# Two attentions and a mixture of experts in one kernel: dispatch tiles ahead of layer norm 3, K 1 and V 1 of the next group among the down products

## The chip, the cores and the metric

One Trainium2 chip, one core. The metric is the device time of one execution in microseconds (us); the median of the runs is shown with their spread. TensorE is called PE below (PEld is its weight loading, which overlaps its matmuls), VectorE is DVE, ScalarE is ACT, GpSimd is POOL, SyncE is SP. A "bank" is one of the eight banks of PSUM, where PE leaves its products.

## The reference

Sixteen batches of 128 latent rows of 128 values pass through two layers, each an attention over 120 context rows and a feed-forward part. The second attention takes each head's keys and values at a stride of 1, 2, 4 or 8, and the second feed-forward part sends each row to its two best of 16 experts and adds a shared path.

```python
def _L0_xattn_ref(latents, context, ...):            # 16 heads of 64
    lat, ctx = layernorm(latents, ...), layernorm(context, ...)
    q, (k, v) = lat @ Wq, split(ctx @ Wkv)
    attn = softmax(clip(q @ k.T * 64 ** -0.5, -11.0, 11.0))
    return (attn @ v) @ Wo + bo
def _L0_ffn_ref(x, ...):
    s = x @ Win + bin_
    g = einsum('btmh,mh->btm', relu(s[..., None] * W1 + b1), W2) + b2
    return g @ Wout + bout
def _L1_xattn_ref(x, ctx, ...):                      # 16 heads of 8, strides 1, 2, 4, 8
    Q, K, V = x @ Wq.T + bq, ctx @ Wk.T + bk, ctx @ Wv.T + bv
    head h: softmax(Q[h] @ K[h, ::stride[h]].T / 8 ** 0.5) @ V[h, ::stride[h]]
    return heads @ Wo.T + bo
def _L1_ffn_ref(x, ...):
    shared = (silu(x @ sfc1.T) * (x @ sfc2.T)) @ sfc3.T
    dispatch = softmax of the two largest of x @ gate_w.T, else zero
    h = silu(einsum('td,ehd->teh', x, w1))
    return einsum('teh,te,edh->td', h, dispatch, w2) + shared
x = x + tanh(g_xattn[0]) * _L0_xattn_ref(_layernorm(x), ctx, ...)
x = x + tanh(g_ffn[0])   * _L0_ffn_ref(_layernorm(x), ...)
x = x + tanh(g_xattn[1]) * _L1_xattn_ref(_layernorm(x), ctx, ...)
x = x + tanh(g_ffn[1])   * _L1_ffn_ref(_layernorm(x), ...)
```

## The kernel before

**Tiles and halves.** The 16 batches go in four groups of four (`G`, `GB`). A group's work has two halves. The A half (names `a_...`) is layer 0: layer norm, the Q, K and V products, scores (L1295), exponentials, a clamp on DVE (`a_clamp`, L814), the sums of the exponentials ("den", L1312), their reciprocals, which go out to DRAM and come back spread over the partitions (`a_rden`, L819), the product with V ("av", L1323), a scaling by 1/den on DVE (`a_norm`, L825), `wo` (L1334), layer norm 2, `up2`, `g2` (L1368) and `down2` (L1376). The B half (`b_...`) is layer 1: layer norm 3 (`a_ln3`, since its input comes out of the A half), its turn by PE (`b_turn3`, L1203), K 1 (`b_k1`, products at L1196 to L1200, ACT at L1128), masked copies of K (`b_kmask`, ACT L1135 and POOL), Q 1, V 1 for each batch (`b_v1`, L1405 to L1407) with its copies into `vd` on DVE (`b_vd`, L891 to L896), scores (L1420), the row maximum and shift, exponentials, the mix with V (L1437), the output residual, layer norm 4, the gate, the experts' `up4` and `down4` (L1508). Ahead of down product e, DVE multiplies the experts' hidden rows by the gate weight of each row (`b_bc`, L1009), which SP loads from DRAM (`disp_rows`, L579) into the buffer `qT` or `probs`.

Most products that feed a decision are made in three passes of high and low parts (L1196, L1197, L1200), so each needs its operand cast to a high part (`xt_hi`) and the difference (`xt_lo`, a "split" on DVE, L719).

**Order.** Everything is unrolled and every engine walks the same handwritten lists of steps; each engine does those steps for which it has a piece, in that order. The A half of group t+1 runs beside the B half of group t, and the next group's normalization of rows and context (prefix `n`) beside both. A list for a group is `head_steps` (layer norm 3's turn, K 1, Q 1, V 1 and the next Q and K products), `loop_steps` (scores to av for four batches, with the B attention woven in), and `end_steps` (`wo` to `down4`). Between group 0 and group 1 stands `boundary_steps`, and behind the last group `tail_steps`, which has the B half alone. A prefix names the group a step belongs to: `a` the group whose A half runs, `b` the one whose B half runs, `n` the next, `f` and `m` their counterparts in the boundary. The stretches on the profile's clock are: first group's A half 0 to 66, boundary 66 to 116, loop 116 to 143, end 143 to 182.5, head to 198, loop to 238, end to 275, head to 293, loop to 332, end to 370, tail to the end.

**Banks and waits.** A table says which bank each product uses, in order of use; a product waits until what stood in its bank before has been moved out (`moved`), and a mover waits until the product is complete (`full`). The B half's banks stand in a table of their own, `STEP_B_BANKS`, where `xT` 1 is the turned layer norm 3:

```python
STEP_B_BANKS = [("k1", 5), (("xT", 1), 6), (("v1", 0), 7), ("q1", 5), (("v1", 1), 6), (("v1", 2), 7), (("v1", 3), 7)]
```

The context of the group after next is turned once per loop (`a_c3t`, PE L1203, in bank 4), cast by ACT (`a_c3`, L1122), and split by DVE (`a_c3s`). At the end of a group the down products run as

```python
for i in range(EB):
    yield ("b_down4", i)
    if i + 2 < EB:
        yield ("b_bc", i + 2)
    if i == 1:
        yield from [("a_down2",), ("a_ln3_stats",)]
    if i == 3:
        yield from [("a_ln3",), ("n_split", 1)]
```

where `a_down2` is the product on PE and the residual "x2" on DVE (L829), and `a_ln3` the normalization (L854). POOL computes the reciprocal standard deviation between them (L661).

## Time and profile before

| | |
|---|---|
| median of 3 runs (447.62, 444.62, 446.6) | 446.6 us |
| the profiled execution, its own time | 446.44 us |
| its span in the profile | 444.7 us |
| mean granted clock of PE | 0.957 of full speed |
| PE busy | 382.3 us, 86% |
| PEld busy | 303.0 us, 68% |
| DVE busy | 264.2 us, 59% |
| ACT busy | 226.6 us, 51% |
| POOL busy | 77.3 us, 17% |

Busy times are sums over the span, so 86% is a mean over stages that differ: PE is nearly full in a head, and idle for much of the tail. A timeline's row has the start in us from the span's start, the busy time in us, the engine, the line, the operation, output and inputs, the tile's shape and the number of instructions; in brackets stands how long the engine was idle before it and what ended that. A table of stretches has a row for each stretch of time with the busy time of each engine in it.

### The profile page before, as it was taken

The page shows a single profiled execution, that of the slowest core. Times are in us where ns is not written, and L with a number is a line of the kernel's source. Part 1 is how long each engine was busy: PE and PEld are TensorE (multiplying, and loading weights), DVE is VectorE, ACT ScalarE, POOL GpSimd, SP SyncE. Part 2 cuts the span into 40 slices and gives each one's busy share as a digit, 9 for nine tenths or more (in the row PEclk, how much of TensorE's full clock was granted, in tenths as well). Part 3 has the DMA queues.
Part 4 walks back from the last instruction along what each step waited for, and adds up shares of the span by engine and source line. Part 5 has one row for each costly group of instructions (what it writes and reads, how often), then busy time and mean ns, then how long its engine had stood idle before and what let it go on. Part 6 is the DMA issues. An engine that isn't in the chain of part 4 may idle for free.

```text
span 444.7 us, 8827 instructions
## 1 busy us (share of the span) xinstructions
PE 382.3 (86%) x3459; PEld 303.0 (68%) x3459; DVE 264.2 (59%) x837; ACT 226.6 (51%) x390; POOL 77.3 (17%) x139
## 2 busy tenths in 40 slices
PE   0699988887999999899999997999998998663876
PEld 0578877365679876777879767787887766452666
DVE  3646945336797755557796835555886555843333
ACT  2567544652756584355766571576562742432420
POOL 3803003040300131400300301401001313001000
PEclk9999999999999999999999999999999999685688
DMA  6832331002011116010223062001120260000062
GB/s 188 216 82 56 73 92 46 2 0 49 25 50 52 47 44 151 25 46 4 72 51 95 0 148 46 25 1 50 49 77 23 52 141 25 1 0 0 1 150 67
DMA packets 24512, 25.79 MB, mean 58 GB/s; under 512 B 6088, under 2 KB 18008, under 8 KB 24344
## 3 DMA queue, kind: packets, MB, share of 16 engines
q1 hardware_dynamic: 24472, 25.23, 22.8%
q8 instruction: 28, 0.46, 0.4%
q14 instruction: 12, 0.10, 0.1%
...
## 4 chain that ended last, share of the span: by engine, by line
PE 59%; DVE 19%; ACT 10%; DMA 4%; issue 3%; POOL 3%; SPq 2%; DVEq 0%
PE ps L1196 8%; PE ps L1203 8%; PE ps L1200 7%; PE ps L1197 7%; PE ps L1508 5%; PE ps L1323 4%; PE ps L1295 4%; PE ps L1312 3%; PE ps L1420 3%; PE ps L1334 3%; PE ps L1437 3%; DVE b_nrm L854 2%; ACT kT L1112 2%; DVE mx L913 2%; DVE p L926 2%
## 5 line engine op out<-in xcount | busy, mean ns | idle before, releaser
L1508 PE MATMUL ps<-down_w,hid 128*128 128x128 f32 x320 | 42.6, 292 | 10.5 <-DVE hid L1009 10.5
L1508 PEld LDWEIGHTS ps<-down_w,hid 128*128 128x128 f32 x320 | 39.9, 204 | 15.1 <-DVE hid L1009 11.8
L659 POOL TENSOR_TENSOR b_rs<-b_mv,eps 128x4 f32<-128x4 f32 x12 | 5.2, 437 | 220.5 <-DVE b_mv L848 220.5
L1099 ACT COPY qT<-ps 128x512 f32<-128x512 f32 x32 | 18.7, 585 | 39.7 <-PE ps L1323 39.7
L1093 ACT ACTIVATE probs<-ps 120x512 f32<-120x512 f32 x64 | 33.0, 602 | 4.8 <-PE ps L1295 4.8
L913 DVE TENSOR_REDUCE mx<-ps 128x4 f32<-128x480 f32 (+1 forms) x64 | 20.6, 386 | 20.5 <-PE ps L1420 20.4
L1295 PE MATMUL ps<-qT,kT 64*120 64x128 f32 x512 | 32.2, 275 | 0.2
L814 DVE TENSOR_SCALAR probs<-probs 120x512 f32<-120x512 f32 x64 | 25.9, 432 | 10.4 <-ACT probs L1093 8.9
L1334 PE MATMUL ps<-wo_s,qT 128*128 128x128 f32 x256 | 30.8, 276 | 1.3 <-DVE qT L825 1.3
L1295 PEld LDWEIGHTS ps<-qT,kT 64*120 64x120 f32 x512 | 29.1, 180 | 3.6 <-issue 3.6
L1323 PE MATMUL ps<-probs,v 120*64 120x128 f32 x512 | 30.9, 274 | 0.0
L1334 PEld LDWEIGHTS ps<-wo_s,qT 128*128 128x128 f32 x256 | 29.5, 192 | 1.8 <-DVE qT L825 1.6
L1177 ACT ACTIVATE hid<-ps 128x512 f32<-128x512 f32 x40 | 23.9, 597 | 11.4 <-PE ps L1200 9.3
L1323 PEld LDWEIGHTS ps<-probs,v 120*64 120x64 f32 x512 | 28.2, 137 | 0.9 <-issue 0.8
L1009 DVE TENSOR_TENSOR hid<-qT,hid 128x512 f32<-128x512 f32 x24 | 15.4, 684 | 20.6 <-DMA qT<-disp_rows 20.6
L1437 PEld LDWEIGHTS ps<-hid,vd 120*64 120x64 f32 x256 | 15.2, 147 | 13.5 <-issue 9.4
L1437 PE MATMUL ps<-hid,vd 120*64 120x128 f32 x256 | 19.3, 297 | 4.4 <-ACT hid L1153 4.4
L825 DVE TENSOR_TENSOR qT<-qT,rb 128x1024 f32<-128x1024 f32 x16 | 19.3, 1205 | 5.3 <-DMA rb<-rden_rows 5.2
L1079 ACT COPY qT<-ps 128x512 f32<-128x512 f32 x22 | 12.9, 585 | 18.6 <-PE ps L1200 18.1
L1312 PE MATMUL ps<-probs,den_sel 120*32 120x128 f32 x512 | 18.1, 276 | 2.5 <-DVE probs L814 2.3
L1153 ACT COPY hid<-ps 120x512 f32<-120x512 f32 x32 | 17.6, 610 | 4.9 <-PE ps L1203 4.9
L1148 ACT ACTIVATE p<-p 128x900 f32<-128x900 f32 x14 | 13.4, 956 | 11.7 <-DVE p L926 11.7
...
## 6 DMA issues: line engine op xcount, KB each, us to landing
...
```

The lines of the kernel that those rows point to most:

```text
L913: last = dve.tensor_reduce(by_heads(mx[:], i), by_keys(s, i), AX.X, ALU.max)
L1093: act.activation(probs[:, c], bank(("s", b, c))[0:S].rearrange("p (i n) -> p i n", i=4), ACT.Exp, scale=DH ** -0.5).then_inc(moved_of(("s" ...
L1196: pe.matmul(dst, hi, rhi, start=True, stop=False)
L1197: pe.matmul(dst, lo, rhi, start=False, stop=False)
L1200: return pe.matmul(dst, hi, rlo, start=False, stop=True)
L1203: return pe.transpose(dst, src, ident[0:rows, 0:rows])
L1295: last = pe.matmul(bank(("s", b, c + s))[0:S, i * N:(i + 1) * N], kT[r, pair, rows], qT[r, pair, b * N:(b + 1) * N], start=True, stop=True)
L1312: last = pe.matmul(bank(("den", b))[32 * j:32 * j + 32, b * N:(b + 1) * N], den_sel[0:S, r, :], p_of(head), start=(r == 0), stop=(r == 3))
L1323: last = pe.matmul(bank(("av", b, i))[64 * s:64 * s + 64, a * N:(a + 1) * N], v0[:, b % 2, h * DH:(h + 1) * DH], p_of(h), start=True, stop ...
L1334: last = pe.matmul(bank("wo")[:, b * D:(b + 1) * D], qT[:, i, b * N:(b + 1) * N], wo0_s[:, i, :], start=(b == 0 and i == 0), stop=(b == GB ...
L1437: last = pe.matmul(bank("mix")[64 * h:64 * h + 64, b * N:(b + 1) * N], vd[:, b, k, h, :], p1T[:, h, k * N:(k + 1) * N], start=(k == 0), st ...
L1508: last = pe.matmul(bank("down4")[:, b * D:(b + 1) * D], hid[:, i, b * N:(b + 1) * N], down_w[:, i, :], start=(i == EB and b == 0), stop=(i ...
```

## The change

No instruction is added or removed but waits; steps change places, and some products change banks.

1. End of a group: tiles 4 and 5 (`b_bc`) are made ahead of the residual x2, tiles 6 and 7 ahead of layer norm 3. A new prefix `e` names the B half of the group whose A half runs. Its K 1 comes behind down product 4, its V 1 of batch 0 behind down product 5, and that batch's `vd` copies ahead of the output residual. They are gone from the head and the tail. V 1 of batch 0 gets bank 6 ahead of the turned rows, V 1 of batch 1 bank 7. The masked copies of K wait for the down products of the group before.
2. Boundary: K 1 ahead of `g2`, V 1 of batches 0 and 1 around `down2`, V 1 of batch 2 behind the first A scores and of batch 3 behind the first B scores; Q 0 ahead of the last `wo` products; the context's turn later and the split behind its cast.
3. Loop: the context's turn uses bank 0 and stands behind `n_norm_stats`; the split follows its cast; the scaling of batch 0 stands inside the third pass (`b == 2`), that of batch 1 at the end of the fourth.
4. Tail: the turn comes first and the masked copies of K behind it.

```diff
-STEP_B_BANKS = [("k1", 5), (("xT", 1), 6), (("v1", 0), 7), ("q1", 5), (("v1", 1), 6), (("v1", 2), 7), (("v1", 3), 7)]
+STEP_B_BANKS = [("k1", 5), (("v1", 0), 6), (("xT", 1), 6), (("v1", 1), 7), ("q1", 5), (("v1", 2), 7), (("v1", 3), 7)]
...
+            if b == 0:
+                use("c3T", 0)
             for i in range(2):
                 use(("av", b, i), 2 + i)
             use(("den", b), 4)
-            if b == 0:
-                use("c3T", 4)
...
 def head_steps():
-            yield from [("b_turn3",), ("b_k1",), ("b_kmask",), ("a_q", 2), ("b_q1",), ("a_q", 3), ("b_v1", 0), ("b_vd", 0), ("a_xb",), ("n_load",)]
-            yield from [("a_q", 4), ("b_v1", 1), ("b_vd", 1), ("a_q", 5), ("a_q", 6), ("b_v1", 2), ("b_vd", 2), ("a_q", 7), ("a_k", 0)]
-            yield from [("b_scores", 0), ("b_shift", 0), ("a_k", 1), ("a_k", 2), ("b_v1", 3), ("a_k", 3), ("a_k", 4), ("b_exp", 0)]
+            yield from [("b_turn3",), ("b_kmask",), ("a_q", 2), ("b_q1",), ("b_v1", 1), ("b_vd", 1), ("a_q", 3), ("a_xb",), ("n_load",)]
+            yield from [("a_q", 4), ("b_v1", 2), ("b_vd", 2), ("a_q", 5), ("a_q", 6), ("a_q", 7), ("a_k", 0)]
+            yield from [("b_scores", 0), ("b_shift", 0), ("a_k", 1), ("b_v1", 3), ("a_k", 2), ("a_k", 3), ("a_k", 4), ("b_exp", 0)]
...
 def loop_steps(first):
                 yield from [("b_probs", b), ("a_clamp", b), ("b_sums", b)]
+                if b == 2:
+                    yield ("a_norm", 0)
...
-                if b == 0:
-                    yield from [("a_c3t",), ("a_c3",), ("a_gather",)]
                 if b < 3:
                     yield [("n_norm_stats",), ("n_norm",), ("a_late_up2",)][b]
-                if b == 1:
-                    yield ("a_c3s",)
-                if b in (1, 2):
-                    yield ("a_norm", b - 1)
+                if b == 0:
+                    yield from [("a_c3t",), ("a_c3",), ("a_c3s",), ("a_gather",)]
+                if b == 3:
+                    yield ("a_norm", 1)
...
 def boundary_steps():
-            yield from [("f_wo", 1, 0), ("f_wo", 1, 1), ("f_wo", 2, 0), ("f_wo", 2, 1), ("n_split", 0), ("n_split", 1)]
-            yield from [("f_wo", 3, 0), ("f_wo", 3, 1), ("a_q", 0), ("f_x1",), ("a_q", 1), ("f_ln2_stats",), ("a_q", 2), ("f_late", 1), ("a_q", 4)]
+            yield from [("f_wo", 1, 0), ("f_wo", 1, 1), ("f_wo", 2, 0), ("f_wo", 2, 1), ("n_split", 0), ("n_split", 1), ("n_q", 0)]
+            yield from [("f_wo", 3, 0), ("f_wo", 3, 1), ("n_qc", 0), ("f_x1",), ("a_q", 1), ("f_ln2_stats",), ("a_q", 2), ("f_late", 1), ("a_q", 4)]
...
-            yield from [("a_k", 2), ("f_late", 3), ("f_g2", 0), ("a_k", 4), ("f_g2", 1), ("a_k", 5), ("f_g2", 2), ("a_k", 6), ("f_g2", 3), ("b_k1",)]
-            yield from [("f_down2",), ("f_ln3_stats",), ("a_q", 3), ("b_v1", 0), ("a_q", 7), ("a_k", 3), ("a_k", 7), ("b_kmask",), ("b_xbias",), ("f_ln3",)]
-            yield from [("b_turn3",), ("a_scores", 0), ("a_exp", 0, 0), ("a_exp", 0, 1), ("b_q1",), ("a_exp", 0, 2), ("a_exp", 0, 3)]
-            yield from [("a_v", 0), ("a_vc", 0), ("b_vd", 0), ("b_v1", 1), ("b_vd", 1), ("a_clamp", 0), ("b_scores", 0), ("b_v1", 2), ("b_shift", 0), ("a_den", 0)]
-            yield from [("b_exp", 0), ("a_rden", 0), ("b_vd", 2), ("b_v1", 3), ("a_av", 0), ("a_c3t",), ("b_vd", 3), ("a_v", 1), ("b_probs", 0), ("b_sums", 0)]
-            yield from [("a_vc", 1), ("b_scores", 1), ("b_shift", 1), ("b_mix", 0), ("a_c3",), ("a_gather",), ("m_norm_stats",), ("b_exp", 1)]
+            yield from [("a_k", 2), ("f_late", 3), ("e_k1",), ("f_g2", 0), ("a_k", 4), ("f_g2", 1), ("a_k", 5), ("f_g2", 2), ("a_k", 6), ("f_g2", 3)]
+            yield from [("e_v1", 0), ("f_down2",), ("e_v1", 1), ("f_ln3_stats",), ("e_vd", 0), ("a_q", 3), ("a_q", 7), ("a_k", 3), ("a_k", 7)]
+            yield from [("b_kmask",), ("b_xbias",), ("f_ln3",), ("e_vd", 1)]
+            yield from [("b_turn3",), ("a_scores", 0), ("a_exp", 0, 0), ("a_exp", 0, 1), ("b_v1", 2), ("b_vd", 2), ("b_q1",), ("a_exp", 0, 2), ("a_exp", 0, 3)]
+            yield from [("a_v", 0), ("a_vc", 0), ("a_clamp", 0), ("b_scores", 0), ("b_v1", 3), ("b_shift", 0), ("a_den", 0)]
+            yield from [("b_exp", 0), ("a_rden", 0), ("a_av", 0), ("b_vd", 3), ("a_v", 1), ("b_probs", 0), ("b_sums", 0)]
+            yield from [("a_vc", 1), ("b_scores", 1), ("b_shift", 1), ("a_c3t",), ("b_mix", 0), ("a_c3",), ("a_c3s",), ("a_gather",), ("m_norm_stats",), ("b_exp", 1)]
...
 def end_steps():
-            for i in range(EB):
-                yield ("b_down4", i)
-                if i + 2 < EB:
-                    yield ("b_bc", i + 2)
-                if i == 1:
-                    yield from [("a_down2",), ("a_ln3_stats",)]
-                if i == 3:
-                    yield from [("a_ln3",), ("n_split", 1)]
+            yield from [("b_down4", 0), ("b_bc", 2), ("b_down4", 1), ("b_bc", 3), ("b_bc", 4), ("b_bc", 5), ("a_down2",), ("a_ln3_stats",)]
+            yield from [("b_down4", 2), ("b_down4", 3), ("b_bc", 6), ("b_bc", 7), ("a_ln3",), ("n_split", 1), ("b_down4", 4), ("e_k1",)]
+            yield from [("b_down4", 5), ("e_v1", 0), ("b_down4", 6), ("b_down4", 7), ("e_vd", 0)]
...
 def early_q(t):
-            return () if t == 1 else (0, 1)
+            return (0,) if t == 1 else (0, 1)
...
 def tail_steps():
-            yield from [("b_k1",), ("b_kmask",), ("b_turn3",), ("b_xbias",), ("b_v1", 0), ("b_vd", 0), ("b_v1", 1), ("b_vd", 1), ("b_q1",),
+            yield from [("b_turn3",), ("b_kmask",), ("b_xbias",), ("b_v1", 1), ("b_vd", 1), ("b_q1",),
                         ("b_v1", 2), ("b_vd", 2), ("b_v1", 3), ("b_vd", 3)]
...
             def b_kmask(t):
+                if t > 0:
+                    wait_full(act, "down4", t - 1)
                 wait_moved(act, "k1", t)
...
                     wait_full(act, ("q", i), t)
+                    if i == 0 and t > 0:
+                        wait_full(act, "wo", t - 1)
                     act.copy(qT[:, i, :], bank(("q", i))).then_inc(moved_of(("q", i)), 1)
```

PE's order at the end of group 0, before. The rows at L1508 are the experts' down products, four instructions each; L1376 is `down2`, L1203 the turn of layer norm 3, and the three of 128x480 are K 1.

```order
L1508 MATMUL ps<-down_w,hid 128x128 x8
L1376 MATMUL ps<-wout_s,g 128x128 x4
L1508 MATMUL ps<-down_w,hid 128x128 x24
L1203 MATMUL ps<-ident,b_nrm 128x128 x4
L1196 MATMUL ps<-c_hi,qk_hi 128x480
L1197 MATMUL ps<-c_hi,qk_lo 128x480
L1200 MATMUL ps<-c_lo,qk_hi 128x480
```

PE's order at the same place, changed (its lines are two further down).

```order
L1510 MATMUL ps<-down_w,hid 128x128 x8
L1378 MATMUL ps<-wout_s,g 128x128 x4
L1510 MATMUL ps<-down_w,hid 128x128 x12
L1198 MATMUL ps<-c_hi,qk_hi 128x480
L1199 MATMUL ps<-c_hi,qk_lo 128x480
L1202 MATMUL ps<-c_lo,qk_hi 128x480
L1510 MATMUL ps<-down_w,hid 128x128 x4
L1407 MATMUL ps<-vo,c_f 120x128
L1408 MATMUL ps<-vo,c_g 120x128
L1409 MATMUL ps<-vo,c_g 90x128
L1510 MATMUL ps<-down_w,hid 128x128 x8
L1205 MATMUL ps<-ident,b_nrm 128x128 x4
```

K 1 and the V 1 products of one batch (L1407 to L1409) now stand between the down products, and the turn behind them all.

DVE's order at the same place, before. L1009 makes a dispatched tile, L829 is first the residual x2 and last the output residual, L854 the normalization of layer norm 3, L719 a split.

```order
L1009 TENSOR_TENSOR hid<-qT,hid 128x512 x4
L829 SCALAR_TENSOR_TENSOR xs<-ps,gates,xbias 128x512
L759 BN_STATS b_stat<-xs 128x6 x4
L846 MEMSET wait_cell 128x1
L848 BN_AGGR b_mv<-b_stat 128x2 x4
L1009 TENSOR_TENSOR hid<-qT,hid 128x512 x2
L854 TENSOR_SCALAR b_nrm<-xs,b_mv,b_rs 128x128 x4
L719 TENSOR_TENSOR cn_lo<-a_f,cn_hi 128x480
L1009 TENSOR_TENSOR hid<-probs,hid 128x512 x2
L829 SCALAR_TENSOR_TENSOR xs<-ps,gates,xs 128x512
```

DVE's order there, changed (its lines are two further up).

```order
L1007 TENSOR_TENSOR hid<-qT,hid 128x512 x6
L827 SCALAR_TENSOR_TENSOR xs<-ps,gates,xbias 128x512
L757 BN_STATS b_stat<-xs 128x6 x4
L844 MEMSET wait_cell 128x1
L846 BN_AGGR b_mv<-b_stat 128x2 x4
L1007 TENSOR_TENSOR hid<-probs,hid 128x512 x2
L852 TENSOR_SCALAR b_nrm<-xs,b_mv,b_rs 128x128 x4
L717 TENSOR_TENSOR cn_lo<-a_f,cn_hi 128x480
L889 COPY vd<-ps 120x2x8 x2
L890 TENSOR_TENSOR vd<-ps,mask_b 120x4x8
L894 TENSOR_TENSOR vd<-ps,mask_b 90x4x16
L827 SCALAR_TENSOR_TENSOR xs<-ps,gates,xs 128x512
```

All eight tiles now stand ahead of the normalization, six of them ahead of the residual, and the `vd` copies of batch 0 (four instructions, L889 to L894) have come in behind the split.

PE's order in the boundary from the first B scores on, before. L1420 is scores, L1405 to L1407 are one batch's V 1, L1312 den, L1323 av, L1203 the context's turn.

```order
L1420 MATMUL ps<-hid 128x450 x2
L1405 MATMUL ps<-vo,c_f 120x128
L1406 MATMUL ps<-vo,c_g 120x128
L1407 MATMUL ps<-vo,c_g 90x128
L1312 MATMUL ps<-probs,den_sel 32x128 x16
L1405 MATMUL ps<-vo,c_f 120x128
L1406 MATMUL ps<-vo,c_g 120x128
L1407 MATMUL ps<-vo,c_g 90x128
L1323 MATMUL ps<-probs,v 64x128 x16
L1203 MATMUL ps<-ident,c_in 128x120 x4
```

PE's order there, changed.

```order
L1422 MATMUL ps<-hid 128x450 x2
L1407 MATMUL ps<-vo,c_f 120x128
L1408 MATMUL ps<-vo,c_g 120x128
L1409 MATMUL ps<-vo,c_g 90x128
L1314 MATMUL ps<-probs,den_sel 32x128 x16
L1325 MATMUL ps<-probs,v 64x128 x16
```

One V 1 is left behind these scores instead of two, and the context's turn has gone further back.

## Rows read from the trace of the kernel before

**Rows 1.** Stretches: us; busy PE, PEld, DVE, ACT, POOL; clock; DMA; GB/s.
```profile
181.00:198.00 17.00, 16.86 (x95) 13.47 (x93) 8.66 (x31) 8.87 (x15) 4.98 (x8) 1.00 0.17 46
```

**Rows 2.** Timeline of PE, end of group 0: start, us, instruction, idle before.
```profile
173.87 1.95 PE L1508 MATMUL ps<-down_w,hid 128*128 128x128 f32 x16
...
176.77 2.05 PE L1508 MATMUL ps<-down_w,hid 128*128 128x128 f32 x16 [0.96 <-DVE hid L1009]
...
180.57 2.05 PE L1508 MATMUL ps<-down_w,hid 128*128 128x128 f32 x16 [1.75 <-DVE hid L1009]
182.46 0.60 PE L1203 MATMUL ps<-ident,b_nrm 128*128 128x128 f32 x4
182.81 0.47 PE L1196 MATMUL ps<-c_hi,qk_hi 128*128 128x480 f32 x1
...
183.55 0.39 PE L1196 MATMUL ps<-lat_hi,wq_hi 128*128 128x512 f32 x1
```

**Rows 3.** Timeline of PE, boundary from group 0 to group 1.
```profile
101.24 1.02 PE L1420 MATMUL ps<-hid 64*128 64x450 f32 x4 [0.67 <-DVE vd L896]
...
106.20 0.48 PE L1405 MATMUL ps<-vo,c_f 128*120 128x128 f32 x2 [2.08 <-DVE vd L896]
```

**Rows 4.** Timelines of PE, ACT and DVE, loop beside group 1's B half.
```profile
209.61 0.60 PE L1203 MATMUL ps<-ident,c_in 120*128 120x120 f32 x4 [0.90 <-DVE a_f L819]
...
224.79 1.23 PE L1312 MATMUL ps<-probs,den_sel 120*32 120x128 f32 x32 [0.89 <-DVE probs L814]
...
210.25 0.56 ACT L1122 COPY c_f<-ps 128x480 f32<-128x480 f32 x1 [0.91 <-PE ps L1203]
...
222.75 1.22 DVE L825 TENSOR_TENSOR qT<-qT,rb 128x1024 f32<-128x1024 f32 x1
```

**Rows 5.** Timelines of PE and ACT, start of the last group's tail.
```profile
371.79 0.38 PE L1405 MATMUL ps<-vo,c_f 128*120 128x128 f32 x2
...
372.44 0.38 PE L1405 MATMUL ps<-vo,c_f 128*120 128x128 f32 x2
...
374.05 0.50 PE L1196 MATMUL ps<-xt_hi,qk_hi 128*128 128x512 f32 x1 [0.79 <-ACT xt_hi L1104]
...
376.52 1.78 PE L1420 MATMUL ps<-hid 64*128 64x450 f32 x8
...
372.25 1.28 ACT L1135 ACTIVATE hid<-k,head_mask 128x480 f32<-128x480 f32 x2
```

**Rows 6.** Timeline of DVE, tail, second pair of dispatch tiles.
```profile
432.52 1.29 DVE L1009 TENSOR_TENSOR hid<-qT,hid 128x512 f32<-128x512 f32 x2 [1.02 <-DMA qT<-disp_rows]
```

**Rows 7.** SP loads, groups 0, 2: issue ns; first, last; landing min/median/max.
```profile
L579 SPq DMA_DIRECT2D qT<-disp_rows x6: 607/607/626, 163.6 to 166.8; - x6
...
DMA to landing us min/median/max: 3.6/4.9/6.3
...
L579 SPq DMA_DIRECT2D qT<-disp_rows x6: 599/607/608, 352.0 to 355.3; - x6
...
DMA to landing us min/median/max: 4.0/5.9/7.4
```

**Rows 8.** Timeline of DVE, end of group 0.
```profile
174.07 0.75 DVE L829 SCALAR_TENSOR_TENSOR xs<-ps,gates,xbias 128x512 f32<-128x512 f32 x1 [1.90 <-PE ps L1376]
...
178.23 1.11 DVE L854 TENSOR_SCALAR b_nrm<-xs,b_mv,b_rs 128x128 f32<-128x128 f32 x4 [0.91 <-POOL b_rs L661]
179.26 0.65 DVE L719 TENSOR_TENSOR cn_lo<-a_f,cn_hi 128x480 fp32r<-128x480 f32 x1
```

**Rows 9.** Timelines of PE and DVE, start of the boundary.
```profile
66.27 2.05 PE L1334 MATMUL ps<-wo_s,qT 128*128 128x128 f32 x16 [1.26 <-DVE qT L825]
...
74.33 1.11 DVE L854 TENSOR_SCALAR b_nrm<-xs,b_mv,b_rs 128x128 f32<-128x128 f32 x4
```

**Rows 10.** Table of stretches, in the tail.
```profile
388.00:396.00 8.00, 5.29 (x51) 3.74 (x50) 5.48 (x17) 3.08 (x5) 0.00 (x0) 0.93 0.00 0
396.00:404.00 8.00, 5.70 (x32) 4.25 (x30) 0.69 (x1) 1.76 (x3) 0.00 (x0) 0.50 0.00 0
```

8 lines of the change are left out of this document (5 added, 3 removed).

## The prediction

> **What bounds the kernel now.** I read the mean clock of the core first (one core, nothing to compare), then the stages by the table of stretches, then PE's idle time in the timelines, each with what ended it, and last the chain of work at the stage borders. TensorE (PE) is the bound nearly everywhere: in the head of a group, from layer norm 3 to the first A scores, it is busy 16.86 of 17.00 us at a granted clock of 1.00 [rows 1]. So in those stages only two things move the time: work taken off PE (the change takes none off) and idle time of PE that earlier work can fill. The reader is to see where that idle time is. At the end of group 0, PE has done down products 2 and 3 by 175.8, waits 0.96 us for a dispatched tile, does 4 and 5, waits 1.75 us, does 6 and 7, and only then turns layer norm 3 at 182.46 [rows 2]. The waits are for VectorE (DVE), which does tiles 6 and 7 after layer norm 3. In the boundary from group 0 to 1, PE waits 0.67 us ahead of the B scores and 2.08 us ahead of the last V 1 product, both for `vd` copies on DVE [rows 3]. In the loops it waits 0.90 us for a reciprocal ahead of the context's turn and 0.89 us for the clamp ahead of the den products [rows 4]. The last group's tail is different: no PE-bound stage, but a chain from engine to engine.
>
> **The ends of groups 0 and 1.** Durations from the rows: one down product (four instructions) 1.95 / 2, about 0.95 us; K 1 from 182.81 to 183.55, 0.74 [rows 2]; one batch's V 1 from 371.79 to 372.44, 0.65 [rows 5]; a pair of dispatched tiles on DVE 1.29 [rows 6]. Nothing is added; K 1 and V 1 (batch 0) move from the head, where PE is the bound, to between the down products. On DVE, tiles 4 and 5 now stand ahead of the residual x2. They need the third pair of loads: last issue 166.8, longest landing 6.3 us, so 173.1 [rows 7]; they end at 174.4, and x2 starts 0.35 us later than its 174.07 [rows 8]. From x2 to the normalization takes 178.23 - 174.07 = 4.16, so that starts at 178.6 and ends at 179.7. Tiles 6 and 7 fit into POOL's rstd, since the fourth pair lands about 2.3 us after the third (432.52 less the wait of 1.02 and less 1.29 puts the pair before it at 430.21 [rows 6]). PE from 173.87 on: products 2, 3 (1.9), 4 (0.95), K 1 (0.74), 5 (0.95), V 1 (0.65), 6, 7 (1.9): 180.96. The turn of layer norm 3 has one new wait: its bank (6) is V 1's first, so it needs `vd` of batch 0, which on DVE comes behind the normalization and the 0.65 us split [rows 8]; for `vd` I take 0.55, from the copy of 0.56 as the nearest [rows 4]: 179.7 + 0.65 + 0.55 = 180.9. So it starts at 181.0 against 182.46, 1.46 earlier, and the head behind it is shorter by 0.74 + 0.65. That is 2.85. I take off 0.25, because the third Q 1 product needs `xt_lo`, which DVE does after the output residual. **2.6 us each, 5.2 for two.** Bounds: 0.85 (rival 1) to 2.85. The K 1 activation on ScalarE (ACT) and the table load lie in ACT's long wait before layer norm 3 and cost nothing; without that cover, 0.64 (half of the two masked copies' 1.28, passes of the same shape [rows 5]).
>
> **From group 2 to the tail.** The third pair lands at 355.3 + 7.4 = 362.7 [rows 7], tiles 4 and 5 end and x2 starts at 364.0, and the same addition, without the split (there is no further group to split for), puts the turn at 364.0 + 4.16 + 1.11 + 0.55 = 369.85. In the tail before, ACT did K 1 and both masked copies (1.28, from 372.25) ahead of the cast of the turned rows, and PE started Q 1 at 374.05 after waiting 0.79 for it [rows 5]. Now the cast comes first: turn 369.85, and with passes of 0.5 to 0.6 each, cast to 371.0, Q 1 full at 372.2 (its third product waits for `xt_lo`), its activation behind the masked copies to 373.05, the last V 1 on PE to 373.5 (my estimates from the rows' passes). First scores at 373.5 instead of 376.52 [rows 5]: **3.0 us.** Bounds 1.5 (if the masked copies hold Q 1's activation) and 3.5.
>
> **The boundary.** K 1 goes into a wait of PE for the up activations, V 1 of batches 0 and 1 into the waits around down2; the start of the turn is unchanged, because q 7, k 3 and k 7 follow each other through bank 3. What remains behind the turn is shorter by V 1 of batch 1 (0.65) and by the two waits, 0.67 and 2.08 [rows 3], since V 1 of batch 2 is copied before the clamps and V 1 of batch 3 no longer stands behind the reciprocal on DVE. That is 3.4; with the Q 1 product's wait for `xt_lo`, now covered by V 1, and fewer changes between kinds of products, up to 4.3. What is late next is DVE's own order (clamp, max, shift, then ACT's exp); before PE needs these probabilities it has the den products (1.23 [rows 4]), the av products, which I put no lower, and one V 1 (0.65), an estimate of 3.1 us, to do. **3.8 us, bounds 1.0 and 4.3.** Q 0 ahead of the last `wo` products: the idle 1.26 before them [rows 9] ends by the batch 3 scaling on DVE, and Q 0's third product needs the split right behind that, so `wo` is 0.75 later and Q 0 done: zero for PE. Layer norm 2 hides the 0.75, since its normalization (74.33 [rows 9]) starts behind a q copy and not behind `wo`; without that cover it costs 0.75.
>
> **The loops.** For group 1's second loop on, c3s (0.65) and the 1/den scaling (1.22 [rows 4]) no longer stand ahead of the clamp of batch 2: the wait of 0.89 goes, in groups 0 and 1; the group 2 loop has none. The scaling of batch 1 now falls into DVE's wait before the merge. The context's turn in bank 0 loses its 0.90 wait, but the next scores use bank 0 and so wait for ACT's copy of it (0.56 [rows 4]), which stands behind the second av copy. Of the 0.90 between 0.17 and all remains; I take 0.35, nearer the low end because the copy of 0.56 now lies on the path, in groups 1 and 2 each. The very first loop has no row of a wait at that place and gets one of the copy's length, which the waits two batches later take up for the most part: -0.2, an estimate. **Sum: 0.9 + 0.9 + 0.35 + 0.35 - 0.2 = 2.3.** Bounds 0.5 and 2.7.
>
> **Sum:** 5.2 + 3.0 + 3.8 + 2.3 = 14.3. The profiled execution took 446.44 us, against a median of 446.6: 446.44 - 14.3 = 432.1, and I say 432.
>
> **Rivals.** (1) *The loads share the engines.* If the third and fourth pair landed together, at 173.1 + 2.3 = 175.4, tiles 4 and 5 would hold x2 until 176.7 and the turn until 183.1: an end then gains 0.75 and not 2.6, and the tail about 1.2: 14.3 - 3.7 - 1.8 = 8.8, so 437.6. The rows speak against it: in the tail the second pair waits 1.02 behind the first [rows 6], one pair after the other. In the Trainium skill, DMA: Bandwidth & Descriptors, section Issuing engines are not separate DMA queues, transfers run on the same 16 engines and interleave; read strictly, that is this rival. (2) *ACT and DVE take the boundary's gain*: only V 1 and half of the smaller wait go, 1.0 instead of 3.8: 434.9, say 435. For it speaks that the chain there runs over DVE; against it the 3.1 us of PE work. (3) *The clock in the tail.* There the granted clock changes between its two levels: 0.93 in 388 to 396, 0.50 in 396 to 404 [rows 10]; these are near 2.4 and at 1.2 GHz. If the stretch at 0.93 fell to the low level, its 5.29 us of PE work would take 5.29 x 0.93 / 0.50 = 9.8, 4.5 more; I put about half of it on the path, since PE waits for others there for 2.7 of 8 us: 434.5. If the other rose, the same step goes the other way: 429.5. The Trainium skill, TensorE: Matmul & The Clock Gate, Part 1, has activity release a throttle that is the default; the trace's two levels agree. (4) *Slower.* x2 stands behind the loads: each us by which the third pair lands later costs 1 us in each of three groups. The 14.3 are gone at 4.8 us later, which is 11.1 us from issue to landing; over 1% slower from 6.3 later, at say 452. For it: group 2 already shows 7.4 against 6.3. Against it: that is the longest of the twelve loads of these two ends [rows 7]. (5) *It does nothing*, because the waits removed come back one instruction later, as at the context's turn; only K 1 and V 1 leave the two heads, 2 x 1.39 = 2.8: 443.7, say 444.
>
> **Chances.** Forecast (430 to 434) 0.57; rival 1 0.12; rival 2 0.13; rival 3 0.07; rival 5 0.07; rival 4 0.04. Range 429.5 to 437.6: it takes in rivals 1, 2 and 3, 0.89 with the forecast; without rival 1, its upper end, too little would be left. A difference of about 1% can be told from no change: faster (forecast, rivals 1 to 3) 0.89, same (rival 5) 0.07, slower (rival 4) 0.04.
>
> **What would show it.** Right: the down products run without the waits of 0.96 and 1.75; the turn starts within 0.3 us of the last of them; no wait of 2.08 in the boundary; the first tail scores at 376.52 - 14.3 = 362.2. Wrong: a wait of the turn for `vd`, of x2 for loads over 0.5 us in groups 0 and 1, of scores for the context's copy over 1 us, or a low granted clock before the tail.

## The result and the profile after

| | before | changed |
|---|---|---|
| median of 5 runs each | 445.3 us (444.62 to 447.62) | 428.31 us (425.14 to 431.3) |
| ratio | | 0.9599, 95% interval 0.9552 to 0.9646 |
| profiled execution, its own time | 446.44 us | 425.14 us |
| its span; mean granted clock | 444.7 us; 0.957 | 423.4 us; 0.987 |

The kernel is faster by 17 us, where 14.3 were forecast, and the time lies 1.2 us below the low end of the range (429.5). The profiled execution is the fastest of its five; the others had a mean clock of 0.964 to 0.968 and took 427.89 to 431.3.

The page of the changed kernel, two of its lines: busy time by engine, and the granted clock of PE in 40 slices, in tenths.

```profile
PE 373.9 (88%) x3459; PEld 295.8 (70%) x3459; DVE 264.7 (63%) x837; ACT 225.9 (53%) x390; POOL 77.3 (18%) x139
PEclk9999999999999999999999999999999999899699
```

PE has as many instructions as before and DVE the same busy time, but PE is busy 8.4 us less (382.3 before). With the same instructions that is the clock for the most part, in the last slices, where the other engines' chain runs.

PE's timeline of the changed kernel at the end of group 0 answers [rows 2].

```profile
170.75 2.84 PE L1510 MATMUL ps<-down_w,hid 128*128 128x128 f32 x24
173.35 0.47 PE L1198 MATMUL ps<-c_hi,qk_hi 128*128 128x480 f32 x1
...
174.09 1.05 PE L1510 MATMUL ps<-down_w,hid 128*128 128x128 f32 x8
174.98 0.38 PE L1407 MATMUL ps<-vo,c_f 128*120 128x128 f32 x2
...
175.63 1.95 PE L1510 MATMUL ps<-down_w,hid 128*128 128x128 f32 x16
177.90 0.63 PE L1205 MATMUL ps<-ident,b_nrm 128*128 128x128 f32 x4 [0.32 <-DVE vd L894]
```

The waits of 0.96 and 1.75 are gone. The down products and the two sets of products between them follow each other without a gap, and the turn waits 0.32 for the `vd` copies, its new wait. In the head behind it, up to the next A scores, PE is busy 14.42 of 14.50 us; the stretch of 181 to 192 us shows it:

```profile
181.00:192.00 11.00, 11.00 (x56) 8.60 (x55) 6.66 (x24) 5.43 (x10) 1.69 (x2) 1.00 0.17 46
```

DVE's timeline at the same place answers [rows 6] and [rows 8].

```profile
168.03 1.29 DVE L1007 TENSOR_TENSOR hid<-qT,hid 128x512 f32<-128x512 f32 x2 [1.01 <-DMA qT<-disp_rows]
170.31 1.29 DVE L1007 TENSOR_TENSOR hid<-qT,hid 128x512 f32<-128x512 f32 x2 [0.99 <-DMA qT<-disp_rows]
171.53 0.74 DVE L827 SCALAR_TENSOR_TENSOR xs<-ps,gates,xbias 128x512 f32<-128x512 f32 x1
...
173.51 1.26 DVE L1007 TENSOR_TENSOR hid<-probs,hid 128x512 f32<-128x512 f32 x2
175.68 1.12 DVE L852 TENSOR_SCALAR b_nrm<-xs,b_mv,b_rs 128x128 f32<-128x128 f32 x4 [0.91 <-POOL b_rs L657]
```

Each pair of loads lands about 2.3 us after the one before: the tiles made from them start at 168.03 and 170.31, each behind a wait that the DMA ended. Tiles 6 and 7 lie in the time in which POOL computes the reciprocal standard deviation, and cost nothing. The forecast of these places, less the 3.11 us by which the changed kernel is ahead here (its first down products start at 162.10 and not 165.21), was 171.3 for x2, 175.5 for the normalization and 177.9 for the turn. They stand at 171.53, 175.68 and 177.90.

PE's timeline in the boundary answers [rows 3]: the rows from the B scores to av, none with a wait.

```profile
102.07 1.02 PE L1422 MATMUL ps<-hid 64*128 64x450 f32 x4
103.03 0.48 PE L1407 MATMUL ps<-vo,c_f 128*120 128x128 f32 x2
...
104.89 1.97 PE L1325 MATMUL ps<-probs,v 120*64 120x128 f32 x32
```

PE's timeline in group 1's loop and at the tail's start answers [rows 4] and [rows 5].

```profile
204.20 2.01 PE L1297 MATMUL ps<-qT,kT 64*120 64x128 f32 x32 [0.65 <-ACT c_f L1122]
...
217.64 1.08 PE L1314 MATMUL ps<-probs,den_sel 120*32 120x128 f32 x32
...
360.41 0.51 PE L1198 MATMUL ps<-xt_hi,qk_hi 128*128 128x512 f32 x1
...
362.87 1.41 PE L1422 MATMUL ps<-hid 64*128 64x450 f32 x6
```

The den products no longer wait. The wait at the context's turn has become 0.65 ahead of the next scores. The tail's first scores come at 362.87 (362.2 was forecast).

The tail in stretches, which answers [rows 10]; the columns are those of [rows 1].

```profile
376.00:384.00 8.00, 5.24 (x64) 4.24 (x64) 4.41 (x15) 3.30 (x6) 0.00 (x0) 1.00 0.00 0
384.00:392.00 8.00, 2.47 (x16) 1.80 (x16) 2.74 (x12) 2.45 (x4) 1.22 (x2) 0.98 0.00 0
392.00:400.00 8.00, 5.62 (x25) 4.04 (x26) 5.27 (x30) 2.38 (x5) 1.01 (x1) 0.59 0.01 2
```

The stretch that had 0.50 for 8 us before, and was followed by more of it, is at full clock here. The clock of the changed kernel was at 0.50 from 392 to 398 us, and for about 3 us ahead of the rows shown, from 368 to 371.

**Where the time went, by stages**, in the two first traces, in us gained. A stage runs from the A scores of one batch to those of another: a loop from a group's batch 0 to its batch 3, an end with the head behind it from batch 3 to the next group's batch 0, the boundary from batch 3 of group 0 to batch 1 of group 1. The first loop -0.25 (forecast -0.2), the boundary 3.51 (3.8), the loop beside group 0's B half 1.37 (0.9), its end and the head 2.38 (2.6), the next loop 1.56 (1.25) and end 2.60 (2.6), the last loop 0.47 (0.35), from there to the tail's first scores 3.29 (3.0). That is 14.93, against 14.3. The start of the kernel, up to the first A scores, lost 1.28 (29.73 to 31.01; in the second pair of traces below it gained 0.59, so a loss by the change is not shown), and the tail behind its first scores gained 7.65 (68.18 to 60.53), where nothing was forecast.

### The profile page after: what moved, and what is told of

Its sections match the earlier page's. It is cut to its first block and busy times, and to the rows that moved or that the text cites. A ratio compares the mean times of both kernels' runs of the same rounds, so it can differ in the third digit from the quotient of the medians.

```text
span 423.4 us, 8836 instructions
## 1 busy us (share of the span) xinstructions
PE 373.9 (88%) x3459; PEld 295.8 (70%) x3459; DVE 264.7 (63%) x837; ACT 225.9 (53%) x390; POOL 77.3 (18%) x139
## 5 line engine op out<-in xcount | busy, mean ns | idle before, releaser
L1510 PE MATMUL ps<-down_w,hid 128*128 128x128 f32 x320 | 40.0, 278 | 3.5 <-DVE hid L1007 3.5
L1510 PEld LDWEIGHTS ps<-down_w,hid 128*128 128x128 f32 x320 | 37.6, 192 | 7.8 <-DVE hid L1007 4.3
L1439 PEld LDWEIGHTS ps<-hid,vd 120*64 120x64 f32 x256 | 13.8, 136 | 12.5 <-issue 7.6
L1439 PE MATMUL ps<-hid,vd 120*64 120x128 f32 x256 | 17.5, 278 | 4.1 <-ACT hid L1155 3.8
L1089 ACT COPY v<-ps 120x512 f32<-120x512 f32 x32 | 18.3, 621 | 0.8 <-PE ps L1202 0.5
```

What stands on the lines that cost most here:

```text
L1089: act.copy(v0[:, b % 2, i * 512:(i + 1) * 512], bank(("v", b, i))[0:S]).then_inc(moved_of(("v", b, i)), 1)
L1439: last = pe.matmul(bank("mix")[64 * h:64 * h + 64, b * N:(b + 1) * N], vd[:, b, k, h, :], p1T[:, h, k * N:(k + 1) * N], start=(k == 0), st ...
L1510: last = pe.matmul(bank("down4")[:, b * D:(b + 1) * D], hid[:, i, b * N:(b + 1) * N], down_w[:, i, :], start=(i == EB and b == 0), stop=(i ...
```

## The experiments

Theory A: the order of the steps is worth about 15 us, all of it ahead of the tail's first scores, and the rest is the granted clock, which falls in idle stretches of PE and not at the same places each time. Theory B: the new order of the tail itself holds the clock up. Each time below is a median; the changed kernel is told apart by its first A scores, its first tail scores and its end.

### Both kernels once more, and with unread work in the tail

The two kernels ran unaltered (after_again, before_again), and then each with products that nobody reads in PE's waits of the tail (after_warm, before_warm), for instance:

```diff
+WARM = {"b_merge": 2, "b_merge_turn": 3, "b_out1": 3, "b_turn4": 17, "b_gate": 3, "b_gate_turn": 2}
...
+def b_warm(t, n):
+    for _ in range(n):
+        pe.matmul(ps[:, 4, :], wq_hi[:, 0:P], wq_hi[:, 0:512], start=True, stop=True)
```

> The changed kernel, unaltered, a second time. Theory A (the order of the steps is worth about 15 us up to the last group's tail; what comes on top is the granted clock in the tail, which falls and rises at places that differ from one execution to the next): from the first A scores to the first tail scores 331.9 us within 0.3 as in the first profile (31.01 to 362.87); times spread from 425 to 431, the higher ones with the lower mean clock; the low stretches of the tail lie elsewhere than at 368 to 371 and 391 to 399. Theory B (the new order of the tail itself keeps the clock up): the low stretches lie at the same places, and the times agree within 1 us.

> The kernel before, unaltered. Theory A: from the first A scores to the first tail scores 346.8 us within 0.3 (29.73 to 376.52 in its first profile); the low clock of the tail lies elsewhere than at 382 to 390, 396 to 420 and 430 to 437, and the mean clock differs from 0.957 by 0.005 or more in some execution. Theory B: the same places, and every execution near 0.957.

> The changed kernel with products that nobody reads, on PE in the waits of the tail (10 behind the first scores, 3 ahead of each mix, 2 to 17 ahead of the merge, the output product, layer norm 4's turn and the gate, 8 behind the first two down products; passes of 512 columns, 0.23 us each at full clock). Theory A: the granted clock stays at 1.00 from the first tail scores on, the tail takes 57 to 59 us instead of 60.5, the time is 421.5 to 424 and the executions agree within 1.5 us. Theory C (the tail's extra gain came from waits, not from the clock): no gain, 425 to 429, the products being pure addition.

> The kernel before with the same unread products at the same places of its tail. Theory A: the clock stays up, the tail from its first scores to the end takes 57 to 60 us instead of 68.2, the time is 436 to 439, and the difference to the changed kernel with these products is 15 us, all of it ahead of the tail. Theory C: 444 to 448, no gain.

| | median (range), us | runs | profile: to the tail's first scores, tail |
|---|---|---|---|
| after_again | 427.77 (424.83 to 430.54) | 6 | 331.45, 64.77 |
| before_again | 445.85 (440.71 to 449.43) | 12 | 348.96, 64.87 |
| after_warm | 422.87 (421.53 to 425.62) | 6 | 332.57, 59.07 |
| before_warm | 439.88 (437.07 to 441.22) | 6 | 349.38, 59.54 |

The two unaltered tails have the same length, 64.8 and 64.9 us. The 7.65 us between the two first profiles were where the clock happened to be low. Theory B falls: in the changed kernel's second profile the clock fell elsewhere and for longer. Two stretches of after_again, and then two of before_again:

```profile
384.00:392.00 8.00, 3.94 (x18) 2.91 (x16) 2.33 (x7) 2.76 (x4) 0.00 (x0) 0.60 0.00 0
392.00:400.00 8.00, 3.80 (x18) 2.59 (x19) 4.29 (x27) 1.13 (x3) 1.82 (x3) 0.50 0.01 2
```

```profile
388.00:396.00 8.00, 5.36 (x60) 3.94 (x58) 7.50 (x26) 3.83 (x6) 0.00 (x0) 1.00 0.00 0
396.00:404.00 8.00, 5.82 (x42) 4.34 (x37) 1.09 (x2) 1.76 (x3) 0.00 (x0) 0.53 0.00 0
```

With unread work the clock is 1.00 through the tail of the changed kernel. A stretch of after_warm:

```profile
380.00:400.00 20.00, 18.76 (x107) 13.64 (x106) 8.14 (x42) 8.49 (x15) 2.22 (x3) 1.00 0.00 1
```

That is worth 4.9 us to the changed kernel and 6.0 to the one before. Theory C, that waits and not the clock made the tail's difference, falls too. But four expectations were missed. before_again was to take 346.8 us up to the tail and took 348.96; before_warm missed its 436 to 439 by 0.9; the two kernels with unread work differ by 17.0 and not by 15; and the six executions of after_warm spread over 4.1 us, not 1.5. The timeline of before_again shows one place, that of [rows 3]:

```profile
106.40 0.78 PE L1405 MATMUL ps<-vo,c_f 128*120 128x128 f32 x2 [2.08 <-DVE vd L896]
106.97 0.63 PE L1406 MATMUL ps<-vo,c_g 128*120 128x128 f32 x2
...
107.96 2.81 PE L1323 MATMUL ps<-probs,v 120*64 120x128 f32 x32
```

Behind the wait of 2.08 the clock is low: a V 1 product takes 0.78 instead of 0.48 and the av products 2.81 instead of 1.97. A wait of the boundary can cost more than its length, and the change takes this wait away. That is 1.2 of the 2.2 us. The other 0.9 lies at the end of group 2, where the clock of before_again is 0.57 from 345 to 349 us. before_warm has low clocks at the same two places.

### One part undone at a time

The base is after_warm (422.87), so that the tail's clock is the same. Ahead of the tail it is not held: the profile of after_warm has 0.50 from 94 to 97 us, which made its boundary 1.7 us longer than that of after_again. With that and the spread of 4.1 us, I put the uncertainty of the differences here at about 1 us, an estimate, and read the stages beside them.

old_tiles_w makes tiles 4 to 7 where they were made before, with K 1 and V 1 left among the down products:

```diff
-("b_down4", 1), ("b_bc", 3), ("b_bc", 4), ("b_bc", 5), ("a_down2",), ...
-("b_down4", 2), ("b_down4", 3), ("b_bc", 6), ("b_bc", 7), ("a_ln3",), ("n_split", 1), ("b_down4", 4), ...
+("b_down4", 1), ("b_bc", 3), ("a_down2",), ...
+("b_down4", 2), ("b_bc", 4), ("b_down4", 3), ("b_bc", 5), ("a_ln3",), ("n_split", 1), ("b_bc", 6), ("b_bc", 7), ("b_down4", 4), ...
```

> The changed kernel with the unread products in its tail (422.9 us), and tiles 4 to 7 made where the kernel before made them; K 1 and V 1 stay among the down products. Theory A (the tiles made early are half of the end's gain): waits for tiles of about 1 us ahead of down products 4 and of some tenths ahead of 6 are back; the turn of layer norm 3 comes 1.45 us later in groups 0 and 1 and 1.26 later in group 2, the first tail scores 4.2 us later after the first A scores (336.8 instead of 332.6), the time is 427. Rival (K 1 and V 1 fill the waits for the tiles, and their moves alone are the gain): 0 to 1 us, 423 to 424.

Measured: 426.93 (4 runs, 426.63 to 427.34), 4.06 us slower; 4.2 were expected. PE's timeline at the end of group 0 has both waits again, the second one cut by K 1 and V 1 but not filled:

```profile
172.50 1.16 PE L1520 MATMUL ps<-down_w,hid 128*128 128x128 f32 x8 [0.96 <-DVE hid L1013]
...
176.30 2.05 PE L1520 MATMUL ps<-down_w,hid 128*128 128x128 f32 x16 [0.44 <-DVE hid L1013]
```

By the stages the three ends are 2.06, 1.46 and 1.36 us longer than in after_warm. So the early tiles are worth 4 to 5 us over three ends, and K 1 and V 1 do not replace them.

old_loops_w takes back bank 0, the place of the context's turn and split, and those of the scalings:

```diff
-            if b == 0:
-                use("c3T", 0)
...
+            if b == 0:
+                use("c3T", 4)
...
-                if b == 2:
-                    yield ("a_norm", 0)
...
-                if b == 3:
-                    yield ("a_norm", 1)
+                if b == 1 and first == 0:
+                    yield ("a_c3s",)
+                if b in (1, 2):
+                    yield ("a_norm", b - 1)
```

> The changed kernel with the unread products in its tail (422.9 us), and the loops as before: the context's turn in bank 4 behind av, its split a pass later, the 1/den scalings of batches 0 and 1 ahead of the clamps of batches 2 and 3. Theory A: the wait of 0.89 ahead of the den products comes back in the loops beside groups 0 and 1, that of 0.90 ahead of the context's turn beside groups 1 and 2 in place of 0.65 ahead of the scores; first A scores to first tail scores 2.3 (the prediction's sum) to 2.7 (read from the two traces) longer, 425.2 to 425.6. Rival 5 of the prediction (the waits come back one instruction later, so the loops' edits do nothing): within 0.5, 423.

Measured: 425.93 (424.09 to 426.98, 4 runs), 3.06 us slower, where 2.3 to 2.7 were expected. In the loop beside group 1's B half the two waits of [rows 4] are back to the hundredth:

```profile
203.51 0.60 PE L1211 MATMUL ps<-ident,c_in 120*128 120x120 f32 x4 [0.90 <-DVE a_f L823]
...
218.69 1.23 PE L1320 MATMUL ps<-probs,den_sel 120*32 120x128 f32 x32 [0.89 <-DVE probs L818]
```

Rival 5 of the prediction falls for the loops. By the stages, against the first trace of the changed kernel, the loops are 2.4 us longer (-0.21, 0.54, 1.60 and 0.50), which is near the 2.3 forecast. Beside group 0's B half the den wait comes back with 0.31 only, and not with 0.89: something else in the change removes the rest there.

late_vd_w puts the copies of V 1 of batch 2 behind the reciprocal and V 1 of batch 3 behind the den products, in the boundary alone:

```diff
-("a_exp", 0, 1), ("b_v1", 2), ("b_vd", 2), ("b_q1",), ...
-("b_scores", 0), ("b_v1", 3), ("b_shift", 0), ("a_den", 0)
-("b_exp", 0), ("a_rden", 0), ("a_av", 0), ("b_vd", 3), ("a_v", 1), ...
+("a_exp", 0, 1), ("b_v1", 2), ("b_q1",), ...
+("b_scores", 0), ("b_shift", 0), ("a_den", 0)
+("b_exp", 0), ("a_rden", 0), ("b_vd", 2), ("b_v1", 3), ("a_av", 0), ("b_vd", 3), ("a_v", 1), ...
```

> The changed kernel with the unread products in its tail (422.9 us); in the boundary the copies of V 1 of batch 2 stand behind the reciprocal on VectorE again and V 1 of batch 3 behind the den products. Theory A (that order made the wait of 2.08): a wait of 1.5 to 2.1 us ahead of the last V 1 is back, the boundary is 2.0 to 2.8 us longer, and where the granted clock falls behind the wait another 1 to 1.5: 425 to 426.5. Rival 2 (ScalarE and VectorE hold the boundary, so the place of V 1 does not matter): under 1 us, 423 to 423.9.

Measured: 427.93 (427.12 to 429.63, 4 runs), 5.06 us slower, above the expected range. The wait is longer than the one before, 2.90, because V 1 of batch 2 no longer stands on PE ahead of the den products (0.84 us in the kernel before): the last V 1 starts 4.93 us after the B scores here and 4.96 there. The clock fell behind it to 0.57:

```profile
106.94 0.48 PE L1413 MATMUL ps<-vo,c_f 128*120 128x128 f32 x2 [2.90 <-DVE vd L900]
107.26 0.38 PE L1414 MATMUL ps<-vo,c_g 128*120 128x128 f32 x2
```

The stretch behind it:

```profile
108.00:112.00 4.00, 4.00 (x35) 3.58 (x32) 1.55 (x8) 1.17 (x2) 0.00 (x0) 0.57 0.50 131
```

old_tail_w leaves the last group's K 1 and V 1 in the tail, with its first steps in the old order:

```diff
-groups = {..., "e": t + 1, "b": t}
+groups = {..., "e": t + 1 if t + 1 < G - 1 else None, "b": t}
...
-yield from [("b_turn3",), ("b_kmask",), ("b_xbias",), ("b_v1", 1), ("b_vd", 1), ("b_q1",),
+yield from [("b_k1",), ("b_kmask",), ("b_turn3",), ("b_xbias",), ("b_v1", 0), ("b_vd", 0), ("b_v1", 1), ("b_vd", 1), ("b_q1",),
```

> The changed kernel with the unread products in its tail (422.9 us); the last group's K 1 and V 1 of batch 0 stay in the tail and its first steps are in the order of before (K 1, masked copies, turn). Theory A: the first tail scores 3.0 (forecast) to 3.3 us (read from the traces) later, 426. Rival (the tail's gain is the clock's and not the order's): with the clock held up no more than 1.4 us, the length of the two sets of products, 424.3.

Measured: 423.71 (423.34 to 424.82, 4 runs), 0.84 us slower, which fits the rival's 1.4 at most and not Theory A. From the first A scores to the first tail scores it took 332.95, which is 1.5 more than after_again and 0.4 more than after_warm, whose profile had a low clock in the boundary. My 3.0 to 3.3 was wrong, because the early tiles of group 2's end stay in this kernel. The last stage settles the size: from the last A scores to the first tail scores it is 50.83 us here and 49.46 in after_warm. So K 1, V 1 and the tail's order together add 1.37, the length of the products (1.39), with the clock at 1.00 in both. In old_tiles_w, which takes back the early tiles alone, the same stage is 50.82.

### Unread work ahead of the tail too

after_full and before_full have unread work in the tail, 44 unread transposes while PE waits for the inputs, and a few products in the boundary's and the gate's waits (7 in the wait of 2.08 of the kernel before). late_k1v1 is after_full with K 1 and V 1 behind the last down product. late_vd_full is late_vd_w with all unread work and 10 products in the wait it opens. after_best has 70 transposes at the start.

```diff
+for _ in range(44):
+    turn(ps[:, 4, 0:P], ident[:])
...
+("e_vd", 0), ("a_q", 3), ("b_fill", "q1", 2), ("a_q", 7), ("b_fill", "q1", 2), ("a_k", 3), ("b_fill", "q1", 2), ("a_k", 7)
```

The edit of late_k1v1:

```diff
-("n_split", 1), ("b_down4", 4), ("e_k1",), ("b_down4", 5), ("e_v1", 0), ("b_down4", 6), ("b_down4", 7), ("e_vd", 0)
+("n_split", 1), ("b_down4", 4), ("b_down4", 5), ("b_down4", 6), ("b_down4", 7), ("e_k1",), ("e_v1", 0), ("e_vd", 0)
```

> The changed kernel with unread products in the tail as before, 44 unread transposes at the start while PE waits for the inputs, 2 unread products ahead of each of q 7, k 3 and k 7 in the boundary, and 3 and 2 ahead of group 2's gate products. Theory A (the clock is what is left over): the granted clock is 1.00 all through, the passes of the first Q products take 0.23 us and not 0.43 from the first on (about 2 us less), executions agree within 1.5 us, 419.5 to 421.5. Theory D (unread products cost as much as the clock gives): 422 to 424.

> The kernel before with unread products at the same places, and 7 in the boundary's wait ahead of the last V 1. Theory A: the clock is 1.00 all through, 434.5 to 436.5, and the difference to the changed kernel with its unread products is 14.9 us within 0.8, what the two first traces show from the first A scores to the first tail scores. Rival E (something besides the order of steps and the clock, such as later landings, is worth 2 us): the difference stays at 17.

> The changed kernel with all unread products, and K 1 and V 1 of the next group behind the last down product, so that only the tiles are early. Theory A (the down products no longer wait for tiles, so K 1 and V 1 lie on PE's path either way, but the turn now waits for copies that start late): 0.8 us in each of three ends, 2.4 us in all, 422 to 423.5. Rival (their place among the down products is worth their whole length, 1.39 each): 4.2 us, 424 to 425. Rival (it is worth nothing once the tiles are early): within 0.5 us.

> The changed kernel with all unread products, and 70 unread transposes at the start instead of 44, which ended 4.26 us ahead of the first real transposes (the clock fell to 0.50 in that wait). Theory A: they end at about 13, the first Q products run at 0.23 us a pass from the first on, 2.5 to 3 us less than with 44: 417.8 to 418.6. Rival (the clock at the start does not follow PE's work): 420 to 421, or later if the 70 take over 11.5 us.

> The changed kernel with all unread products (420.9 us), the copies of V 1 of batches 2 and 3 late in the boundary as in the earlier run, and 10 unread products in the wait of 2.90 that this opens. Theory A: the clock stays at 1.00 behind the wait; what is left is the wait and the V 1 in front of av, 3.5 to 4.0 us: 424.4 to 424.9. Rival (the wait alone cost the whole 5 us of the earlier run): 426.

| | median (range), us | runs | profile: to the tail's first scores, tail |
|---|---|---|---|
| after_full | 420.89 (420.03 to 421.81) | 6 | 330.46, 58.44 |
| before_full | 437.24 (436.77 to 437.98) | 6 | 346.50, 58.13 |
| late_k1v1 | 424.05 (422.66 to 424.75) | 6 | 333.30, 58.29 |
| late_vd_full | 424.36 (422.77 to 424.91) | 5 | 333.74, 58.48 |
| after_best | 421.96 (420.71 to 422.64) | 5 | 331.27, 58.20 |

after_full and before_full hold the clock at 1.00 from 30 us to within 2 us of their ends, and each kernel's executions agree within 1.8 us, where the unaltered ones spread over 6 to 9. At the start the clock was not held (0.50 up to 21 and 23 us), where 1.00 was expected, and before_full lies 0.7 above its range. The difference is 16.35 us at the medians; in the traces it is 0.77 ahead of the first A scores, 16.04 from there to the tail's first scores, and -0.31 in the tail. So the order of the steps is worth about 16 us; what the unread products themselves cost is not measured, and in the boundary the two kernels have them at different places. 14.9 within 0.8 was expected, so this was low, and 16.35 lies nearer to rival E (it stays at 17). A long stretch of after_full, and one of before_full:

```profile
120.00:360.00 240.00, 236.63 (x2270) 191.06 (x2265) 164.34 (x518) 142.85 (x246) 42.60 (x64) 1.00 0.24 59
```

```profile
120.00:376.00 256.00, 241.34 (x2326) 193.52 (x2325) 167.13 (x527) 144.24 (x249) 43.78 (x65) 1.00 0.22 55
```

By stages, in the order used above: -0.23, 3.18, 1.37, 3.11, 1.57, 3.14, 0.46 and 3.44. Against the two first traces it is the ends that gain: the turn's wait of 0.32 for `vd` is not there in after_full.

```profile
174.37 1.95 PE L1526 MATMUL ps<-down_w,hid 128*128 128x128 f32 x16
176.16 0.62 PE L1211 MATMUL ps<-ident,b_nrm 128*128 128x128 f32 x4
```

This is not the clock, which is 1.00 in these ends in both traces of the changed kernel. It is the loads: SP issued them 28.6 us after the last A scores in after_full and 29.3 in the first trace, and the third pair of tiles starts 38.32 us after those scores instead of 39.03. after_again, which is unaltered, has both: 38.52 and no wait of the turn at the end of group 0, 39.08 and a wait of 0.60 at the end of group 1. So rival E is right in part: when the loads come moves the ends of groups 0 and 1 by up to 0.8 us in the changed kernel. In the kernel before it moves nothing there, as its turn stands 47.8 to 47.9 us after the last A scores in all four of its traces.

late_k1v1 is 3.16 us slower, where 2.4 was expected; its 424.05 lies in the range of the rival that gave K 1 and V 1 their whole length (4.2 us). In the traces it is 2.84, nearly 1 in each of three ends, between the two. Its timeline shows the down products in one piece, K 1 and V 1 behind them, and the turn held by the copies:

```profile
170.26 5.52 PE L1526 MATMUL ps<-down_w,hid 128*128 128x128 f32 x48
175.54 0.47 PE L1204 MATMUL ps<-c_hi,qk_hi 128*128 128x480 f32 x1
...
177.76 0.63 PE L1211 MATMUL ps<-ident,b_nrm 128*128 128x128 f32 x4 [0.67 <-DVE vd L900]
```

late_vd_full is 3.47 us slower than after_full (3.28 in the traces), just below what was expected, where late_vd_w was 5.06 slower than after_warm. With the clock held up behind it, the late copies cost 1.6 us less by the medians, and the boundary is 1.4 us shorter (61.03 against 62.41). late_vd_full and after_best ran on another chip than after_full; the kernel before took 446.43 on that chip and 445.8 on this one, so some 0.6 us of these differences may be the chip's. The row of the same stretch as above:

```profile
108.00:112.00 4.00, 4.00 (x45) 3.47 (x45) 1.66 (x8) 1.17 (x2) 0.00 (x0) 1.00 0.40 110
```

after_best missed. With 44 transposes the row at the start is

```profile
1.89 7.53 PE L1211 MATMUL ps<-ident 128*128 128x128 f32 x44 [1.89 <-POOLq L605]
13.67 0.95 PE L1211 MATMUL ps<-ident,x_nrm 128*128 128x128 f32 x4 [4.26 <-DVE x_nrm L784]
```

and with 70

```profile
1.89 9.93 PE L1211 MATMUL ps<-ident 128*128 128x128 f32 x70 [1.89 <-POOLq L605]
13.32 0.66 PE L1211 MATMUL ps<-ident,x_nrm 128*128 128x128 f32 x4 [1.51 <-DVE x_nrm L784]
...
17.81 0.76 PE L1204 MATMUL ps<-lat_hi,wq_hi 128*128 128x512 f32 x1 [2.37 <-ACT lat_hi L1066]
18.37 0.63 PE L1205 MATMUL ps<-lat_hi,wq_lo 128*128 128x512 f32 x1
```

The last 26 took 2.40 us, so the clock had risen, and the real transposes ran fast (0.66 against 0.95). It fell again in the waits of 0.83 and 2.37 behind them, ahead of the first Q products, which still take 0.63. Nothing was gained, and the median is 1.07 us above after_full. The fastest version found is after_full: 420.89 us, a ratio to the kernel before of 0.9455 (0.9419 to 0.9491).

## Why the prediction was right or wrong

**What bounds the kernel, and the ends: right, in part by luck.** The waits went where it said, and the three times at the end of group 0 were met within 0.25 us. Rival 1 did not happen: the third pair of loads landed 2.3 us after the second, the fourth in POOL's time. The Trainium skill's rule (DMA: Bandwidth & Descriptors, Issuing engines are not separate DMA queues), read as the prediction read it, would have put the turn at 183.1 - 3.11 = 180.0; the trace has 177.90. The term of 2.6 for each end measured 2.38 and 2.60 in the first traces: the turn came 1.21 and 1.44 us earlier (1.46 forecast), and the way from the turn to the A scores was 1.17 shorter (0.74 + 0.65 - 0.25 = 1.14 forecast, so taking off 0.25 was right). One sign of being wrong did show: a wait of the turn for `vd`, 0.32 behind the last down product, where the prediction allowed 0.3. In after_full and before_full the term is 3.1. There the loads came earlier, the wait is gone, and the down products with K 1 and V 1 take 6.67 us, where the prediction's addition has 7.09. That addition was 0.4 too long, and loads that came as late as the prediction took them hid it.

**From group 2 to the tail: right, the sum and its two parts.** 3.29 and 3.44 against 3.0. The turn of layer norm 3 there, in the kernel before:

```profile
371.35 0.60 PE L1203 MATMUL ps<-ident,b_nrm 128*128 128x128 f32 x4
```

and in the changed kernel:

```profile
359.08 0.66 PE L1205 MATMUL ps<-ident,b_nrm 128*128 128x128 f32 x4
```

Counted from the last A scores, the turn came 1.91 us earlier (371.35 - 369.85 = 1.5 forecast), and from the turn to the first scores it took 3.79 instead of 5.17, 1.38 less (1.5 forecast). old_tail_w bears out the second part: its turn is where after_warm has it, and behind the turn it takes 1.39 longer. It took back K 1, V 1 and the order at once, so how much of that is the cast that comes first is not shown.

**The boundary: right within its bounds.** 3.51 and 3.18 against 3.8, and rival 2 did not happen. Behind the first A scores the gain is 3.82 and 3.79, as forecast. Ahead of them 0.31 and 0.61 were lost, already at layer norm 2's turn: the place of Q 0 ahead of `wo`, put at zero, stands there and is the likely cause, but no run undid it alone. late_vd_full shows that putting the copies late costs about 3.3 us at full clock; V 1 of batch 2 stays early in it, so this is not quite the order of before.

**The loops: a size was off.** 3.15 and 3.17 against 2.3, above the upper bound of 2.7. In group 1's loop a short wait of 0.19 behind the context's turn went as well. Beside group 0's B half the wait of 0.73 ahead of the turn of the B exponentials is 0.17 now; but old_loops_w has 0.17 there too, so that gain is not the loops' edits. By themselves these are worth the 2.4 us that old_loops_w shows.

**The step that failed: the sum made against one execution at one clock.** "446.44 - 14.3 = 432.1" holds the clock of the profiled execution for both kernels, and its terms were too small together. Of the 3.8 us between 432.1 and 428.31, the execution stood 1.1 above the median of its own kernel. With the clock held ahead of the tail, the order of the steps is worth 1.7 more than the sum of 14.3: the ends 1.05 and the loops 0.87 more, the last stage 0.44 more, the boundary 0.62 less. The remaining 1.0 is by the medians 0.6 of clock and 0.3 of start and tail: with unread work the kernel before gains 8.1 us (445.3 to 437.24), the changed one 7.4 (428.31 to 420.89). Rival 3 saw the tail's clock but bounded it at 2.5 us either way from two stretches, where unaltered executions of one kernel spread over 9 (440.2 to 449.44 in 17). It did not see that a wait ahead of the tail, such as the 2.08, costs its length and in some executions the clock behind it: the prediction priced waits by their idle time alone. A low clock before the tail, which it named as a sign of being wrong, showed in before_again and after_warm. That activity releases the throttle, the rule of the Trainium skill (TensorE: Matmul & The Clock Gate, Part 1) that stood beside rival 3, agrees with the tails at 1.00 in after_full and before_full.

What is open: which of an execution's waits the clock falls behind. Two profiles of one kernel differ there, and no run here controls it but by filling the wait. Open too is why SP issues the loads at an end 0.75 us sooner in one execution than in another.
